# Attention on one core: another order of the units within a slot

**Profile.** How to read it: one execution, slowest core, us unless ns; L and a number is a source line. 1 busy time by engine, 2 the same in 40 slices (tenths; PEclk the granted TensorE clock), 3 DMA queues, 4 the chain that set the end, 5 groups by cost and what they waited for, 6 DMA issues and landing times. The chain is left out here.

```text
span 1684.8 us, 22832 instructions
## 1 busy us (share of the span) xinstructions
PE 1392.0 (83%) x7040; PEld 871.1 (52%) x7041; DVE 749.0 (44%) x1763; ACT 489.2 (29%) x1011; POOL 465.0 (28%) x609
## 2 busy tenths in 40 slices
PE   4499999998679999969999991678787864888993
PEld 2244444444364566546666661265555654555662
DVE  7676666666234111112222225375858474422224
ACT  2346666666331100112222120213030301202341
POOL 0023333333102500022222220334243321245772
PEclk9779999999879999989999996799898985798997
DMA  2122222220047000021111103400000002302225
GB/s 100 31 51 49 50 50 51 50 51 21 2 171 309 1 0 0 0 75 35 37 38 37 37 29 118 180 1 1 1 1 1 1 1 74 92 1 66 97 95 186
DMA packets 48269, 92.07 MB, mean 55 GB/s; under 512 B 12700, under 2 KB 25180, under 8 KB 46044
## 3 DMA queue, kind: packets, MB, share of 16 engines
q1 hardware_dynamic: 37884, 68.46, 12.8%
q0 software_dynamic: 10304, 22.59, 4.3%
HBM read 69.05 MB, written 21.97 MB: 54 GB/s over the span
## 5 line engine op out<-in xcount | busy, mean ns | idle before, releaser
L452 DVE TENSOR_REDUCE attn_neg<-attn_bank_s 128x1 f32<-128x384 f32 (+3 forms) x352 | 210.5, 637 | 108.7 <-PE attn_bank_s L525 78.4
L480 ACT ACTIVATE attn_PT<-attn_bank_e 128x512 f32<-128x512 f32 (+1 forms) x352 | 188.0, 559 | 122.0 <-PE attn_bank_e L539 118.7
L1169 PE MATMUL m0r_gu<-m0w_up,m0r_xgT 128*128 x468 | 176.6, 527 | 0.0
L523 PE MATMUL attn_bank_s<-attn_KT,attn_QT 72*128 72x384 bf16 (+3 forms) x512 | 140.4, 315 | 5.7 <-DMA attn_KT<-attn_q 5.7
L967 PE MATMUL m0s_gu<-m0s_XT,m_w_shared_gu 128*128 (+1 forms) x320 | 140.9, 602 | 0.0
L420 POOL TENSOR_SCALAR_AFFINE_SELECT attn_PT<-attn_PT 128x512 f32<-128x512 f32 x128 | 81.3, 635 | 197.6 <-ACT attn_PT L480 197.6
L539 PE MATMUL attn_bank_e<-attn_QT,attn_KT 75*128 75x256 bf16 (+3 forms) x512 | 127.8, 303 | 1.2 <-DMA attn_QT<-attn_m 0.7
L1169 PEld LDWEIGHTS m0r_gu<-m0w_up,m0r_xgT 128*128 128x128 f32 x468 | 86.8, 192 | 78.3 <-issue 76.3
L555 PE MATMUL attn_bank_o<-attn_PT,attn_values 128*32 128x512 f32 (+3 forms) x1024 | 97.2, 450 | 25.4 <-POOL attn_PT L420 24.7
L1119 DVE TENSOR_TENSOR m0r_h<-m0r_silu,m0r_gu 128x640 f32<-128x640 f32 x39 | 32.0, 821 | 186.3 <-ACT m0r_silu L1093 186.3
L525 PE MATMUL attn_bank_s<-maskq,identb 128*128 128x128 bf16 x512 | 102.4, 227 | 0.0
(11 more groups left out here) (282 smaller groups left out, 2443.6 us busy)
## 6 DMA issues: line engine op xcount, KB each, us to landing
m0w_up<-m_up SPq DMA_DIRECT2D x8, 1280.0 KB, 17.2
attn_QT<-attn_q SPq DMA_DIRECT2D x48, 192.0 KB
m1w_up<-m_up SPq DMA_DIRECT2D x4, 1408.0 KB, 13.3
m0r_pair<-m_y SPq DMA_DIRECT2D x16, 256.0 KB, 3.7
m1r_pair<-m_y SPq DMA_DIRECT2D x16, 256.0 KB, 3.8
attn_q<-attn_SQ SPq DMA_DIRECT2D x16, 240.0 KB, 2.4
m_w_down_early<-m_down SPq DMA_DIRECT2D x4, 768.0 KB, 26.5
m_w_down_early<-m_down SPq DMA_DIRECT2D x4, 704.0 KB
```

The source lines that it names most:

```text
L452: dve.tensor_reduce(neg[:, g % 2].rearrange("p (a i) -> p a i", i=ST)[:, a0:a1, i], by_head(bank_s[at % BANKS_S], a1 - a0, (i + 1) * P), A ...
L480: act.activation(PT[:, (ST * g + j) % PTS, a0 * width:a1 * width], bank_e[at % BANKS_E][:, 0:(a1 - a0) * width], ACT.Exp, scale=SCALE).the ...
L523: pe.matmul(bank[:, at0:at0 + width], QT[0:STACK, m % RING, a, half, i * P:(i + 1) * P], KT[0:STACK, m % RING, half, 0:width], start=True, ...
L1169: mm = pe.matmul(gu[:, i, 0:n], xgT[:, u % 2, c * P:(c + 1) * P], W["up"][:, bass.ds(e, 1), c, col:col + n].rearrange("p a n -> p (a n)"), ...
```

**Starting point.**

| what | value |
|---|---|
| time, median of 3 runs | 1691.31 us (1685.34 to 1692.91) |
| time of the profiled execution | 1686.49 us |
| its span | 1684.8 us |
| TensorE busy, whole span | 1392.0 us (83%) |
| VectorE, ScalarE, GpSimd busy | 749.0, 489.2, 465.0 us |
| maxima, L452, VectorE | 210.5 us in 352 operations |
| exponentials, L480, ScalarE | 188.0 us in 352 operations |
| selection, L420, GpSimd | 81.3 us in 128 operations |
| values, L555, TensorE | 97.2 us in 1024 matmuls |
| TensorE busy from 200 to 250 us | 45.79 us, granted clock 1.00 |
| VectorE, ScalarE, GpSimd busy there | 32.88, 32.96, 16.00 us |

**Reference program.**

```python
# 32 query heads and 8 key/value heads of 8 channels each; SCALE = 8 ** -0.5
q = (x @ wq.T).reshape(bs, seq_len, N_HEADS, HEAD_DIM).transpose(0, 2, 1, 3)
...
q = _apply_rope(q, cos, sin)
k = _apply_rope(k, cos, sin)
k = jnp.repeat(k, N_REP, axis=1)
v = jnp.repeat(v, N_REP, axis=1)
attn = jnp.einsum('bhqd,bhkd->bhqk', q, k) * SCALE
attn = jnp.where(causal, -jnp.inf, attn)
attn = jax.nn.softmax(attn, axis=-1)
out = jnp.einsum('bhqk,bhkd->bhqd', attn, v)
out = out.transpose(0, 2, 1, 3).reshape(bs, seq_len, D_MODEL)
return out @ wo.T
```

**Modification.** The list SLOT gets another order; the steps and their offsets stay as they are, but for round 2 of the values, which moves from its own slot to the next (offset 0 to -1). Round 0 of the values now comes after E unit 7 rather than after E unit 5, round 1 after S unit 9, and rounds 2 and 3 both after E unit 4 of the next slot. N stands right ahead of round 0. E units 1 to 10 come ahead of the S units with which they were paired, so that S unit 10 with P closes the slot.

```diff
-SLOT = [("E", 0, 0), ("C", 3, -1), ("T", 0, 6), ("S", 0, 2), ("S", 1, 2), ("E", 1, 0), ("V", 3, -1), ("O", 0, -1), ("S", 2, 2),
-        ("E", 2, 0), ("M", 0, 1), ("L", 0, 5), ("L", 1, 4), ("MR", 0, 1), ("S", 3, 2), ("E", 3, 0), ("C", 0, 0), ("N", 0, -1),
-        ("S", 4, 2), ("E", 4, 0), ("S", 5, 2), ("E", 5, 0), ("V", 0, 0), ("S", 6, 2), ("E", 6, 0), ("S", 7, 2), ("E", 7, 0),
-        ("C", 1, 0), ("S", 8, 2), ("E", 8, 0), ("S", 9, 2), ("E", 9, 0), ("V", 1, 0), ("C", 2, 0), ("S", 10, 2), ("E", 10, 0),
-        ("P", 0, 2), ("V", 2, 0)]
+SLOT = [("E", 0, 0), ("T", 0, 6), ("S", 0, 2), ("E", 1, 0), ("C", 3, -1), ("S", 1, 2), ("E", 2, 0), ("M", 0, 1), ("L", 0, 5), ("L", 1, 4),
+        ("MR", 0, 1), ("S", 2, 2), ("E", 3, 0), ("C", 0, 0), ("S", 3, 2), ("E", 4, 0), ("V", 2, -1), ("V", 3, -1), ("O", 0, -1),
+        ("S", 4, 2), ("E", 5, 0), ("S", 5, 2), ("E", 6, 0), ("S", 6, 2), ("E", 7, 0), ("C", 1, 0), ("N", 0, -1), ("V", 0, 0),
+        ("S", 7, 2), ("E", 8, 0), ("S", 8, 2), ("E", 9, 0), ("C", 2, 0), ("S", 9, 2), ("V", 1, 0), ("E", 10, 0), ("S", 10, 2), ("P", 0, 2)]
```

**After the run.** Change in run time: -2.4%.

| what | before | after |
|---|---|---|
| time, median | 1690.83 us (1685.34 to 1692.91, 4 runs) | 1647.76 us (1645.96 to 1653.03, 4 runs) |
| ratio to before | | 0.9755, 95% interval 0.9723 to 0.9788 |
| span of the profiled execution | 1684.8 us | 1644.2 us |
| first turning of the output projection | 445.03 us | 405.93 us |
| one slot, between turnings of the maxima, mean of 28 | 10.67 us | 9.45 us |

The kernel is 43 us faster, 36 to 47 us by the interval. The attention ends 39.1 us earlier (445.03 less 405.93), which is nearly all of the 40.6 us between the two spans. The remaining 1.5 us lies in the rest of the program, which the change doesn't touch.

The account below looks back on a forecast made before the run. TensorE was taken to set the attention's pace: 1.5 us a slot from three stops, less a new wait of 0.3 to 0.45 us, net 1.1 us times 32, about 35 us. Forecast 1656 us, range 1643 to 1677.

Parts of the forecast that it names:

- new wait: At the turning of the maxima, TensorE waits for the last score unit's split; expected 0.3 to 0.45 us a slot.
- three stops in each slot: TensorE's waits before the change: values round 1 0.44 us, round 3 0.22 us, turning of the result 0.28 us; all should go.
- A gain of 1.5 us a slot: TensorE in the attention: 0.94 us of idle time plus about 0.6 us of draining saved, before the new wait's cost.
- the 0.2 us assumed for each: Pipeline draining at each TensorE stop, counted as busy in the rows; estimated about 0.2 us more from start to start.
- Every round well over a microsecond behind its selection: Values on TensorE: each round comes well over a microsecond after GpSimd's selection, round 3 some four microseconds.
- The turning of the result three units after ScalarE's copy of the maxima: On TensorE: the turning comes three units after that copy, so its 0.28 us wait for the shared bank should go.
- ScalarE's exponentials wait for round 2, but have room: ScalarE's exponential for unit 4 also waits for round 2 of the values, with three banks in between; no cost booked.
- The way to a slower kernel: Late values delay exponentials behind three PT tiles, TensorE lacks banks: net loss 0.3 us a slot, about 1701 us; slower 0.04.
- Net 1.1 us a slot: Attention slot on TensorE: 1.5 us won less the new wait, times 32 slots about 35 us, giving 1656 us.

**Why the prediction was right, and where it was off.**

The main cause of the 43 us: in the old order, rounds 1 and 3 of the values stood right behind GpSimd's causal selection of their rows, and TensorE, which sets the pace of the attention, waited for it in every slot. With the selection left out of the old order the kernel took 1658.42 us against 1688.21, 29.8 us less; left out of the new order it changed nothing (1645.61 against 1647.76 us). The rest comes from the grouping of rounds 2 and 3 and from the turning of the result, less one new wait. By slot, from the starts of TensorE's matmuls:

| part of the change | us a slot | shown by |
|---|---|---|
| waits of rounds 1 and 3 for the selection | -0.80 | old order without the selection: slot 10.67 to 9.87 |
| rounds 2 and 3 behind each other | -0.23 | the two put apart: slot 9.45 to 9.68 |
| the turning of the result next to round 0, both without a wait | -0.46 | starts in the traces before and after; no run of its own |
| new wait of the maxima's turning for the split | +0.29 | the turning put one pair later: slot 9.45 to 9.16 |
| sum | -1.20 | measured 10.67 to 9.45, -1.22 |

The third line is read so: from E unit 3 to the turning passed 0.66 us (273.06 to 273.72) where the unit alone takes 0.22, so 0.44 us were lost; from E unit 5 to round 0 passed 0.25 us (264.13 to 264.38) where the unit alone takes 0.16, so 0.09 us were lost; and the turning itself takes 0.07 us more now (257.00 to 257.53, against 263.05 to 263.51). No run changed this alone, but the last three lines together are checked by two: with the selection left out of both orders the slot was 9.87 us in the old one and 9.44 us in the new one, 0.43 us less, where the lines make 0.40.

Point by point:

- That TensorE sets the pace of the attention, and that its three stops in each slot go: right. The waits for the selection fell from 24.7 to 0.2 us, and the one at the turning of the result from 8.8 us to nothing.
- A gain of 1.5 us a slot, 0.94 us of it idle time and about 0.6 us draining: the size was right, the first three lines of the table make 1.49 us, but it was right by luck. The rows' idle time understates a stop, as expected (0.44 us booked at round 1, 0.51 us recovered), yet by less than the 0.2 us assumed for each: 0.07 us at rounds 1 and 3, and 0.16 us at the turning, 0.30 us in all. What was missing came from the grouping of rounds 2 and 3, 0.23 us, which the prediction didn't name.
- Every round well over a microsecond behind its selection, and round 3 some four: right for rounds 0 and 1, which start 1.41 and 1.33 us after their selections end, and wrong for round 3. GpSimd makes the split of the maxima first, so round 3's selection ended at 254.35 us and the block of rounds 2 and 3 began at 255.03 us. It was early enough, so nothing hung on it. Round 2 is the one with room to spare.
- The turning of the result three units after ScalarE's copy of the maxima: misread. In the new list E units 3 to 7 and rounds 2 and 3 stand between the turning of the maxima and that of the result, so that they start 3.19 us apart (253.81 to 257.00). The conclusion held: the wait for that copy is gone.
- A new wait of 0.3 to 0.45 us at the turning of the maxima: right in place, just under the lower edge in size, 0.29 us a slot, of which the rows book 0.22 us as idle. The split came 2.29 us after the last S unit's start (260.92 to 263.21), against 2.31 us in the kernel before; the work between was 2.05 us (2.34 less 0.29), where 1.9 to 2.0 us had been counted. The wait was laid on the missing values behind that unit, but it hangs on the pairing as well: with the old pairs and the new places of the values it came once, 0.5 us, instead of 30 times.
- ScalarE's exponentials wait for round 2, but have room: right. ScalarE idled 9.6 us over the stage for it, 29 times, and TensorE waited once, 0.3 us, for a bank of exponentials. The way to a slower kernel that rested on this did not come.
- Net 1.1 us a slot, 35 us in all, 1656 us: the slot gained 1.22 us, the attention ended 39.1 us earlier, and the time was 1647.76 us. The net gain per slot was sized too low by 0.1 us, since the new wait took 0.29 us and not the 0.4 us by which 1.5 became 1.1; over 32 slots that is some 4 us. 1.5 us of the span are outside the attention. The remaining 2.5 us lie within the spread of the runs (1645.96 to 1653.03 us).

The three stops were added up as if each were its own. They are not: with the turning of the result moved alone, the kernel gained 4 us (1684.04 against 1688.21), since TensorE then stood 0.28 us early at round 0, whose selection ended 0.10 us before the values started. The sum held because the change moved everything behind its selection at once. The new wait behaves in the same way: with the maxima's turning one pair later the undisturbed slot fell to 9.16 us, but the first scores by key of a slot then waited 5.8 us in all for the maxima to be reloaded, and the time stayed at 1646.51 us.

It could be had back another way. The prediction booked no gain for the new pairing of the score units, and that was right: with the old pairing and the new places of the values the kernel took 1641.67 us against 1647.76, the slot was 9.15 us, the new wait was all but gone, and the first scores by key waited 1.6 us in all for the reload. By the slot, the reversed pairs are the one part of the change that cost something.

**What to carry to other kernels.**

Where the pacing engine walks through a fixed list, put each consumer behind its producer by the whole chain between them (exponential, selection, semaphore), and not right behind it: here the time from the end of a selection to the start of its values grew from 0.14 to 1.33 us in one round and from 0.14 to 0.68 us in the other, and that was worth 0.80 us in a slot of 10.67 us, with no operation taken out. Read what a stop costs from start to start, since the rows' idle time is only part of it, and before adding up several stops ask which wait stands next behind each; moving one step alone gave 4 us, where its row promised about 9. Every such move shortens the time of some other chain: look for the one with the longest trip, here the maxima's store and reload, before moving a step of it later.

**What the runs showed of the hardware.**

A change of TensorE from full matmuls in bf16 to the values' matmuls in float32, which write 32 partitions each (128*32 in the rows), and back, costs time that no row books as idle. Rounds 2 and 3 apart took 0.57 and 0.36 us to the next start and together 0.79, and 0.09 us more are lost ahead of each change: 0.23 us a slot. The Trainium skill, "TensorEngine Tiling (Array Packing)", section "Key Properties", says that a change of tiling mode drains TensorE. The run with the rounds apart agrees with that in its 0.23 us, though the type changes there as well. Other rows speak for the width of the output and against the type. The turning of the maxima is bf16 like the units around it but writes 48 partitions (128*48), and E unit 2 ahead of it takes 0.30 us to the next start (272.35 to 272.65) where such a unit takes 0.22. The turning of the result is float32 but writes all 128, and E unit 7 ahead of it takes 0.17 us (256.83 to 257.00) where such a unit takes 0.16. So in these traces a change to a narrow output costs 0.08 to 0.09 us ahead of it in either type, and a change of type alone 0.01 us. The time lost behind the values isn't separated in this way.

The granted clock of TensorE rose at different moments at the start of the stage. In the profiled executions of the kernel before and of the one without the selection, windows of 10 us show (us; busy us and instructions of PE, PEld, DVE, ACT, POOL; granted clock; DMA share; GB/s), first before, then without the selection:

```profile
100.00:110.00 10.00, 9.62 (x61) 3.79 (x60) 5.67 (x10) 5.51 (x11) 2.08 (x4) 0.74 0.27 68
110.00:120.00 10.00, 9.06 (x85) 4.84 (x87) 6.63 (x13) 6.50 (x13) 3.16 (x8) 1.00 0.15 37
```

```profile
100.00:110.00 10.00, 10.00 (x43) 3.51 (x41) 5.00 (x8) 4.79 (x10) 0.00 (x0) 0.50 0.33 68
110.00:120.00 10.00, 9.72 (x75) 5.15 (x72) 4.86 (x10) 4.89 (x10) 0.83 (x4) 0.77 0.15 36
```

A clock of 0.50 is 1.2 GHz, 1.00 is 2.4 GHz. In the second kernel TensorE was busier, 10.00 and 9.72 us against 9.62 and 9.06, and yet it got the full clock later: the second slot took 15.38 us against 11.72 us. This kernel's profiled execution took 1665.29 us, 7 us more than its median of 1658.42 us; the 3.7 us of that slot can be about half of it. Why the clock rose later isn't shown.
